# A transformer layer with eight experts on one core: values spread by ScalarE, TensorE's expert loop unrolled, final groups regrouped

## Chip, core and metric

The kernel runs on 1 core of one Trainium2 chip. The metric is the device time in microseconds (us) of one execution, the median over runs.

## What is computed

`x` is (4, 1024, 128) in f32: 4096 tokens of 128 channels, four sequences. The layer has two halves, each followed by a layernorm without weights. Cut to what matters:

```
q = silu(x @ Wq); k = silu(x @ Wk); v = x @ Wv          # 16 heads of 8 channels
q, k = rope(q), rope(k)
energy = (q . k) * tril(ones)                            # causal, no softmax
out = (energy . v) * sigmoid(x @ Wg1 @ Wg2)
out = layernorm(out) * ln_w + ln_b; x = layernorm(x + out @ Wo)

logits = x @ gate_w; top_v, top_i = top_k(logits, 2); top_p = softmax(top_v)
expert_out = sum over the two experts e of top_p * ((silu(x @ Wg[e]) * (x @ Wu[e])) @ Wd[e])   # 8 experts, inner 352
shared = (silu(x @ Sg) * (x @ Su)) @ Sd                  # inner 176
x = layernorm(x + expert_out + shared)
```

## The kernel before

The five engines (PE is TensorE, DVE VectorE, ACT ScalarE, POOL GpSimd, SP SyncE) each run their own hand-written program and meet at semaphores. `TILES` = 32 token tiles of `P` = 128.

**Attention steps.** Each engine loops over steps s (all unrolled); in one step every engine works on several tiles at different stages. Since there is no softmax, the attention is linear: tiles of 128 tokens add to a running state (`states`), and only the 64-token blocks next to the diagonal are computed as energies. The order of PE in a step is `bank_p(s)` (router logits L563 to L565, ranks, the transpose of x1 L585, the output projection L588), `proj(s+3)` (q, k and v of a tile, L476 and L480), `attend(s-1)` (L533, L534, L539), `energies(s)` (L507), `products_of(s)` (L519) and `turn(s+1)` (gate and transposes, L491 to L493). L533 waits for `products_masked`, which DVE raises at L951; L480 and L476 write the bank `b_in`.

L480 exists for the values' layout. `attend` wants v in a zero-padded form (`v_spread`) whose partitions are 64-token halves with alternate heads; L480 computes v once more by four 64x64 matmuls, placed so that the heads already sit in the partition half where they are wanted. ACT then copies twice (L755), each copy staying in its half.

In a step ACT does `squares` (L791), `x1T_hi` (L781), `keys_copy` (L772, L775), `silu_qk` (L743), `v_copy` (L749, L750, L755), `normalise` (L799, which writes x1 and releases PE's L585) and `queries_copy` (L766, which waits for PE's L493). DVE does the masks (L941), the masked products (L951), x1T's low half (L1003), the routing in two of four steps, rope's sum (L931), L973, L981, L961, L989, L996 and the cosine product (L923). POOL does `powers` (L1282, L1284), then, from the first ranked quad on, two scatters of x1 rows (L1290, each 128 rows of 528 bytes, to the rows of the chosen expert), the running state (L1269) and the sine product (L1255). Four tiles are a quad; a quad is routed and ranked together.

**Expert tiles.** After the steps come the shared expert (L605 to L622) and then 39 slot tiles of 256 rows (`SLOT_TILES`), each with one expert. SP loads the rows (L441), PE transposes them (L659), ACT and DVE split them into two f16 halves (L864, L1177), PE does gate and up (L674 to L676, 18 matmuls), ACT the silu (L872), DVE the product (L1189), PE the down matmuls (L690, 12 issues), ACT scales by the routing weight (L883), POOL scatters the 256 rows of the result to `ydram` (L1322, two scatters). `slot_steps` writes these programs: the first `peel` rounds of U = 4 tiles as straight code, the rest up to tile 35 as a hardware loop of four tiles a round, the last three tiles and the lagging stages as straight code again. PE, ACT, DVE and SP peel 2 rounds; POOL has its own loop.

**Tail.** A result row of `ydram` belongs to a token and a choice; `index_constants` gives the place. When the scatters of the real tiles have landed, SP loads both choices for 8 groups of 512 tokens (L451, 16 loads of 256 KB, 512 bytes a piece). Groups 0 to 2 (`SUMS_ON_DVE`) are added by DVE (L1220, L1222), the others by PE through identity matmuls (L721 to L725) into PSUM. DVE takes the moments (L1227, L1230), POOL adds epsilon and raises to -1/2 (L1336, L1339, behind its last scatters), `final_scale` on DVE makes the shift (L1208), one group behind the moments, and ACT normalises four tiles a group (L903); group 5 (`FINALS_ON_DVE`) is normalised by DVE (L1213). SP stores (L459).

## Time and profile before

| | |
|---|---|
| median of 3 runs | 459.8 us (456.75 to 463.84) |
| profiled execution | 455.66 us |
| its span, first to last instruction | 453.8 us |
| PE / DVE / ACT / POOL busy | 84% / 55% / 49% / 51% |
| mean granted clock of PE | 0.932 |

The profile is of one execution. "Granted clock" 1.00 is 2.4 GHz, 0.50 is 1.2 GHz. In a timeline row the brackets give how long the engine stood idle in front of it, and who released it; "issue" is time for which the profile shows no releaser, and "remote" or "another core or an unknown queue" a release whose sender it can't name. Matmuls are pipelined and their ends are modelled.

### The profile page before, as it was taken

The numbers are of one execution on the slowest core, as the hardware profiler recorded it, in microseconds if no ns is written. First come the engines' busy times: TensorE is split into PE (matmuls) and PEld (weight loads), VectorE is DVE, ScalarE is ACT, GpSimd is POOL, SyncE is SP. The second block draws the span as 40 slices with busy tenths as digits, with TensorE's granted clock in tenths as the row PEclk, the third lists the DMA queues.
The fourth block names the chain that finished last, engine by engine and source line by source line (L and its number), as shares of the span: only waits on it lengthen the run. The fifth ranks groups of instructions, "written<-read, shape, count | busy, mean of one in ns | idle before, by whom it ended". The sixth has DMA issues, their size and how long they took to land.

```text
span 453.8 us, 13321 instructions
## 1 busy us (share of the span) xinstructions
PE 380.3 (84%) x4434; PEld 291.2 (64%) x4435; DVE 247.5 (55%) x824; ACT 224.2 (49%) x797; POOL 230.1 (51%) x302
## 2 busy tenths in 40 slices
PE   4899998998879798886775989789998799999790
PEld 2467775665656565564443769778986788888540
DVE  1577995656656657656656644434433344443662
ACT  2668776465565657443311224445544345554353
POOL 3486636464664646656576003444553444455382
PEclk9999999796998969788888999999998999999896
DMA  8955001011111101000013312222221222221954
GB/s 233 292 149 147 15 16 31 25 32 32 33 32 32 38 21 38 25 20 32 19 52 93 78 38 71 55 66 72 70 70 47 59 65 70 65 71 46 305 168 120
DMA packets 43410, 33.38 MB, mean 74 GB/s; under 512 B 4784, under 2 KB 40816, under 8 KB 43216
## 3 DMA queue, kind: packets, MB, share of 16 engines
q1 hardware_dynamic: 38496, 23.19, 19.0%
q0 software_dynamic: 4544, 9.45, 6.4%
q8 instruction: 31, 0.51, 0.5%
q14 instruction: 19, 0.16, 0.1%
q10 hardware_dynamic: 320, 0.08, 0.1%
HBM read 21.16 MB, written 13.56 MB: 77 GB/s over the span
## 4 chain that ended last, share of the span: by engine, by line
PE 63%; DVE 10%; issue 9%; ACT 6%; another core or an unknown queue 5%; POOL 4%; SPq 1%; DMA 1%; DVEq 0%; ACTq 0%; POOLq 0%
PE b_p L690 9%; PE b_es L507 6%; PE b_es L674 4%; PE b_es L676 4%; PE b_es L519 4%; PE b_es L675 3%; PE b_in L476 3%; PE b_o L539 3%; PE b_o L533 2%; PE b_es L605 2%; DVE masked_energies L941 2%; ACT turns L766 2%; PE b_es L606 2%; PE b_es L607 2%
## 5 line engine op out<-in xcount | busy, mean ns | idle before, releaser
L1322 POOL DMA_INDIRECT ydram<-ffn_staged,slot_meta x78 | 75.1, 963 | 108.7 <-ACT ffn_staged L883 88.2
L1189 DVE TENSOR_TENSOR ffn_staged<-ffn_staged,b_es 128x256 f32<-128x256 f32 x79 | 32.5, 420 | 84.8 <-ACT ffn_staged L872 64.4
L1290 POOL DMA_INDIRECT rows<-x_rows,place x64 | 64.8, 1012 | 19.0 <-issue 16.7
L766 ACT ACTIVATE turns<-b_turn,const_sb 128x128 f32<-128x128 f32 x128 | 36.5, 368 | 55.6 <-PE b_turn L493 44.7
L690 PE MATMUL b_p<-w_down,ffn_staged 128*128 (+1 forms) x468 | 59.4, 277 | 0.9 <-ACT ffn_staged L883 0.9
L674 PE MATMUL b_es<-slots_T,w_hi 128*128 128x256 f16 x158 | 43.8, 277 | 18.0 <-DVE slots_T L1177 14.2
L690 PEld LDWEIGHTS b_p<-w_down,ffn_staged 128*128 128x128 f32 (+1 forms) x468 | 56.1, 193 | 1.2 <-issue 1.1
L941 DVE TENSOR_TENSOR masked_energies<-b_es,const_sb 128x512 f32<-128x512 f32 x64 | 41.6, 684 | 20.3 <-remote 19.4
L872 ACT ACTIVATE ffn_staged<-b_es 128x256 f32<-128x256 f32 x79 | 29.4, 383 | 34.8 <-PE b_es L676 22.4
L883 ACT ACTIVATE ffn_staged<-b_p,slot_meta 128x128 f32<-128x128 f32 x78 | 24.4, 365 | 42.2 <-PE b_p L690 42.2
L676 PE MATMUL b_es<-slots_T,w_lo 128*128 128x256 f16 x158 | 43.8, 277 | 0.0
L675 PE MATMUL b_es<-slots_T,w_hi 128*128 128x256 f16 x158 | 43.6, 276 | 0.0
L1282 POOL TENSOR_TENSOR var_eps<-stat,const_sb 128x2 f32<-128x2 f32 x33 | 6.9, 210 | 68.6 <-ACT squares_out L791 68.5
L507 PE MATMUL b_es<-turns 32*64 32x128 f32 x1024 | 36.4, 303 | 3.9 <-issue 3.1
L476 PE MATMUL b_in<-w_raw,xT_ring 128*128 128x384 f32 x64 | 29.4, 544 | 8.2 <-DMA ln_w_b<-in_ln 6.7
L799 ACT ACTIVATE x_rows<-x_plus,x_shift,rstd 128x256 f32<-128x256 f32 x32 | 19.2, 600 | 24.8 <-DVE x_shift L981 24.2
L1255 POOL TENSOR_TENSOR turned_qk<-qk,const_sb 128x256 f32<-128x256 f32 x32 | 24.4, 763 | 13.6 <-ACT qk L743 13.6
L674 PEld LDWEIGHTS b_es<-slots_T,w_hi 128*128 x158 | 15.4, 98 | 23.2 <-issue 21.1
L507 PEld LDWEIGHTS b_es<-turns 32*64 32x64 f32 x1024 | 20.2, 139 | 14.5 <-issue 11.6
L533 PE MATMUL b_o<-turns,states 128*128 128x128 f32 x56 | 14.1, 336 | 16.8 <-DVE products L951 16.6
L519 PE MATMUL b_es<-v_rows,roped 128*128 128x256 f32 x64 | 25.5, 484 | 0.0
L1284 POOL TENSOR_TENSOR rstd<-var_eps,const_sb 128x2 f32<-128x2 f32 x33 | 23.7, 717 | 2.6
(216 smaller groups left out, 933.1 us busy)
## 6 DMA issues: line engine op xcount, KB each, us to landing
ffn_staged<-rows SPq DMA_DIRECT2D x39, 132.0 KB
x_rows<-ydram SPq DMA_DIRECT2D x16, 256.0 KB, 4.4
xT_ring<-in_xT SPq DMA_DIRECT2D x32, 64.0 KB, 1.9
x_sb<-in_x SPq DMA_DIRECT2D x4, 512.0 KB, 6.3
out<-x_sb SPq DMA_DIRECT2D x8, 256.0 KB, 2.3
ffn_staged<-in_Wg SPq DMA_DIRECT2D x1, 1408.0 KB, 7.0
ffn_staged<-in_Wu SPq DMA_DIRECT2D x1, 1408.0 KB, 6.8
ydram<-ffn_staged,slot_meta POOLq DMA_INDIRECT x78
```

Of the source, the lines that this page charges most:

```text
L476: nc.tensor.matmul(b_in[:, 0:3 * P], x_t, w_raw[:, :], start=True, stop=True)
L507: mm = nc.tensor.matmul(b_es[H * h:H * h + H, g, P * c:P * c + P], keys[g], queries[g][:, 2 * h:2 * h + 2, H * c:H * c + H], start=True, s ...
L519: nc.tensor.matmul(products_ps, roped[:, k, P:2 * P], v_rows[:, k, :, :].rearrange("p a n -> p (a n)"), start=True, stop=True).then_inc(pr ...
L674: nc.tensor.matmul(o, w, slots_T[:, j % 2, 0, :], start=True, stop=False)
L675: nc.tensor.matmul(o, w, slots_T[:, j % 2, 1, :], start=False, stop=False)
L676: mm = nc.tensor.matmul(o, wlo, slots_T[:, j % 2, 0, :], start=False, stop=True)
L690: mm = nc.tensor.matmul(y_ps[:, b * P:(b + 1) * P], hidden_T[0:n, k % 2, c, b * P:(b + 1) * P], w_down_flat[0:n, bass.ds(e * (IC * P) + c ...
L766: nc.scalar.activation(turns[:, t % TR, j * P:(j + 1) * P], b_turn[:, P:2 * P], ACT.Copy, scale=C("spread")[:, j:j + 1])
L941: nc.vector.tensor_tensor(masked_energies[:, t % 2, 2 * r:2 * r + 2, :].rearrange("p c (b n) -> p c b n", n=H), b_es[:, 2 * r:2 * r + 2, 0 ...
L1189: ins = nc.vector.tensor_tensor(hidden_T[:, j % 2, c, :], silu_gate[:, j % 2, c, :], up_banks[j % 2][c][:, SLOTS:], ALU.mult)
L1290: nc.gpsimd.indirect_dma_start(out=rows, out_offset=bass.IndirectOffsetOnAxis(ap=place[:, t // R, c, t % R:t % R + 1], axis=0), in_=x1_row ...
L1322: nc.gpsimd.indirect_dma_start(out=ydram, out_offset=bass.IndirectOffsetOnAxis(ap=slot_meta[:, j, b, 0:1].bitcast(u32), axis=0), in_=scale ...
```

## The change

Six edits:

1. The values: `proj` drops L480 and `projected` rises with L476. `v_copy` fills `v_spread` from the ordinary v columns by four copies of 64 partitions and 64 columns in place of two of 128 columns; two of the four go from one half of the partitions to the other.
2. `slot_steps` on PE is called with `peel` = `SLOT_TILES // U` = 9, and then no hardware loop is made; ACT, DVE, SP and POOL keep theirs.
3. The result rows of a token stand at p * 32 + t instead of t * 128 + p in `ydram`, so that a partition's four tiles of a group are one piece of 2 KB in the loads of the tail.
4. The slot rows are loaded with two neighbouring rows per partition (one piece of 1056 bytes) instead of two rows 128 apart.
5. The tail: DVE adds groups 0 to 3, PE 4 to 7; DVE normalises group 6 instead of 5; `final_scale` runs two groups behind the moments instead of one.
6. POOL's second row scatter of a step stands behind the running state and the sine product.

```diff
-SUMS_ON_DVE = 3
-FINALS_ON_DVE = (5,)
+SUMS_ON_DVE = 4
+FINALS_ON_DVE = (6,)
...
-    pairs = (np.arange(TOP)[None, None, :] * TOKENS + np.arange(TILES)[None, :, None] * P + p).reshape(P, -1)
+    pairs = (np.arange(TOP)[None, None, :] * TOKENS + np.arange(TILES)[None, :, None] + p * TILES).reshape(P, -1)
...
-            with eng.Fori(peel, n // U) as i:
-                for j in range(U):
-                    body(i, j)
+            if peel < n // U:
+                with eng.Fori(peel, n // U) as i:
+                    for j in range(U):
+                        body(i, j)
...
-                sp.dma_start(slot_rows[:, j, :, :], rows[bass.ds(at, SLOTS), :].rearrange("(b p) w -> p b w", p=P)).then_inc(slots_loaded[j], 16)
+                sp.dma_start(slot_rows[:, j, :, :], rows[bass.ds(at, SLOTS), :].rearrange("(p b) w -> p b w", p=P)).then_inc(slots_loaded[j], 16)
...
-                    sp.dma_start(dst[:, FT * q:FT * q + FT, :], ydram[c * TOKENS + q * FT * P:c * TOKENS + (q + 1) * FT * P, :]
-                                 .rearrange("(t p) c -> p t c", p=P)).then_inc(results_loaded[q], 16)
+                    sp.dma_start(dst[:, FT * q:FT * q + FT, :], ydram[c * TOKENS:(c + 1) * TOKENS, :]
+                                 .rearrange("(p t) c -> p t c", p=P)[:, FT * q:FT * q + FT, :]).then_inc(results_loaded[q], 16)
...
-                nc.tensor.matmul(b_in[:, 0:3 * P], x_t, w_raw[:, :], start=True, stop=True)
-                for c in range(2):
-                    for h in range(2):
-                        w_half = w_raw[:, 2 * P:].rearrange("k (g h n) -> k g h n", g=4, h=2)[:, :, h, :]
-                        mm = nc.tensor.matmul(b_in[H * h:H * h + H, 3 * P + H * c:3 * P + H * c + H], x_t[:, H * c:H * c + H], w_half,
-                                              start=True, stop=True, tile_position=(0, H * h))
-                mm.then_inc(projected, 1)
+                nc.tensor.matmul(b_in[:, 0:3 * P], x_t, w_raw[:, :], start=True, stop=True).then_inc(projected, 1)
...
-            slot_steps(pe, experts, SLOT_TILES, 1, 2)
+            slot_steps(pe, experts, SLOT_TILES, 1, SLOT_TILES // U)
...
-                for h in range(2):
-                    spread = bass.AP(v_spread, offset=h * H * VR * 512 + (t % VR) * 512 + 2 * h * HD, ap=[[VR * 512, H], [64, 8], [32 + HD, 2], [1, HD]])
-                    ins = nc.scalar.activation(spread, b_in[H * h:H * h + H, 3 * P:4 * P].rearrange("q (a b d) -> q a b d", b=2, d=HD), ACT.Copy)
+                for c in range(2):
+                    for h in range(2):
+                        spread = bass.AP(v_spread, offset=h * H * VR * 512 + (t % VR) * 512 + 256 * c + 2 * h * HD, ap=[[VR * 512, H], [64, 4], [32 + HD, 2], [1, HD]])
+                        values = b_in[H * c:H * c + H, 2 * P:3 * P].rearrange("q (g h b d) -> q g h b d", h=2, b=2, d=HD)[:, :, h, :, :]
+                        ins = nc.scalar.activation(spread, values, ACT.Copy)
...
-                if q:
-                    final_scale(q - 1)
+                if q >= 2:
+                    final_scale(q - 2)
+            final_scale(FINALS - 2)
             final_scale(FINALS - 1)
...
                     scatter(first, 0)
-                    scatter(first, 1)
                 add_state(s - 1)
                 rope_sin(s + 3)
+                if first is not None:
+                    scatter(first, 1)
```

On PE, in an attention step, this stands between the output projection and attend. Before:

```order
L585 MATMUL b_p<-const_sb,x_rows 128x128
L588 MATMUL b_p<-rhs,gated_out 128x256
L476 MATMUL b_in<-w_raw,xT_ring 128x384
L480 MATMUL b_in<-w_raw,xT_ring 64x64 x4
L533 MATMUL b_o<-turns,states 128x128
L534 MATMUL b_o<-turns,products 128x64
```

and now:

```order
L580 MATMUL b_p<-const_sb,x_rows 128x128
L583 MATMUL b_p<-rhs,gated_out 128x256
L477 MATMUL b_in<-w_raw,xT_ring 128x384
L528 MATMUL b_o<-turns,states 128x128
L529 MATMUL b_o<-turns,products 128x64
```

The four 64x64 matmuls are gone, and L533 (now L528) follows the projection directly.

On PE, at the end of a round of four expert tiles, the last down matmuls, the branch and the loads of the next tiles' experts (`tile_list`) stood so before:

```order
L690 ISA
L690 MATMUL b_p<-w_down,ffn_staged 128x128 x4
L368 REGISTER_ALU
L368 COMPARE_AND_BRANCH
L663 TENSOR_LOAD tile_list
L663 ISA x2
```

and now, between one tile and the next:

```order
L685 ISA
L685 MATMUL b_p<-w_down,ffn_staged 128x128 x4
L658 TENSOR_LOAD tile_list
L658 ISA x2
L669 ISA
L669 MATMUL b_es<-slots_T,w_hi 128x256
```

The branch is gone; PE's program has 2209 rows where it had 1312.

On DVE, in the tail, groups 2 and 3 (sums L1220 and L1222, moments, then the shift of an earlier group) stood so before:

```order
L1208 SCALAR_TENSOR_TENSOR final_shift<-final_mean_var,final_inverse 128x4
L1220 TENSOR_TENSOR x_sb<-x_sb,x_rows 128x512
L1222 TENSOR_TENSOR x_sb<-x_sb,x_rows 128x512
L1227 BN_STATS final_parts<-x_sb 128x6 x4
L1230 BN_AGGR final_mean_var<-final_parts 128x2 x4
L1208 SCALAR_TENSOR_TENSOR final_shift<-final_mean_var,final_inverse 128x4
L1227 BN_STATS final_parts<-b_in 128x6 x4
```

and now:

```order
L1217 TENSOR_TENSOR x_sb<-x_sb,x_rows 128x512
L1219 TENSOR_TENSOR x_sb<-x_sb,x_rows 128x512
L1224 BN_STATS final_parts<-x_sb 128x6 x4
L1227 BN_AGGR final_mean_var<-final_parts 128x2 x4
L1205 SCALAR_TENSOR_TENSOR final_shift<-final_mean_var,final_inverse 128x4
L1217 TENSOR_TENSOR x_sb<-x_sb,x_rows 128x512
L1219 TENSOR_TENSOR x_sb<-x_sb,x_rows 128x512
```

The first shift, which waits for POOL, has moved behind group 2, and group 3 has two additions of its own.

## Rows read from the trace of the kernel before

**Rows 1.** The page: busy us, share, instructions; granted clock in 40 slices
```profile
PE 380.3 (84%) x4434; PEld 291.2 (64%) x4435; DVE 247.5 (55%) x824; ACT 224.2 (49%) x797; POOL 230.1 (51%) x302
...
PEclk9999999796998969788888999999998999999896
```

**Rows 2.** The chain that ended last, by engine
```profile
PE 63%; DVE 10%; issue 9%; ACT 6%; another core or an unknown queue 5%; POOL 4%; SPq 1%; DMA 1%; DVEq 0%; ACTq 0%; POOLq 0%
```

**Rows 3.** Stretches: us, PE, PEld, DVE, ACT, POOL busy (instructions), clock, DMA, GB/s
```profile
100.00:120.00 20.00, 17.11 (x206) 11.47 (x205) 11.70 (x42) 10.04 (x42) 10.18 (x15) 0.83 0.11 32
...
320.00:340.00 20.00, 19.42 (x176) 17.94 (x175) 8.43 (x26) 10.48 (x33) 10.04 (x11) 1.00 0.28 73
```

**Rows 4.** Timeline of PE, two clean attention steps: start, us, engine, line
```profile
49.00 0.81 PE L476 MATMUL b_in<-w_raw,xT_ring 128*128 128x384 f32 x2
49.74 0.45 PE L480 MATMUL b_in<-w_raw,xT_ring 128*64 128x64 f32 x8
50.15 0.49 PE L533 MATMUL b_o<-turns,states 128*128 128x128 f32 x2
...
53.58 0.81 PE L476 MATMUL b_in<-w_raw,xT_ring 128*128 128x384 f32 x2
...
55.20 0.49 PE L533 MATMUL b_o<-turns,states 128*128 128x128 f32 x2 [0.44 <-DVE products L951]
```

**Rows 5.** Timeline of PE, starts of L476 in a disturbed quad
```profile
129.30 0.49 PE L476 MATMUL b_in<-w_raw,xT_ring 128*128 128x384 f32 x1
...
139.57 0.49 PE L476 MATMUL b_in<-w_raw,xT_ring 128*128 128x384 f32 x1
...
156.13 0.49 PE L476 MATMUL b_in<-w_raw,xT_ring 128*128 128x384 f32 x1
```

**Rows 6.** Timeline, all engines, the same quad's first step
```profile
130.49 1.29 DVE L941 TENSOR_TENSOR masked_energies<-b_es,const_sb 128x512 f32<-128x512 f32 x2 [1.62 <-remote]
...
132.16 0.49 PE L533 MATMUL b_o<-turns,states 128*128 128x128 f32 x2 [1.57 <-DVE products L951]
```

**Rows 7.** Groups of ACT by line: busy us, mean ns, idle before, releasers
```profile
L766 ACT ACTIVATE turns<-b_turn,const_sb 128x128 f32<-128x128 f32 x128 | 36.5, 368 | 55.6 <-PE b_turn L493 44.7 <-remote 10.8
L755 ACT ACTIVATE v_spread<-b_in 64x128 f32<-64x128 f32 x64 | 17.8, 278 | 0.4
```

**Rows 8.** POOL's timeline in that step; last, a row of the waits
```profile
132.06 0.20 POOL L1282 TENSOR_TENSOR var_eps<-stat,const_sb 128x2 f32<-128x2 f32 x1 [0.94 <-ACT squares_out L791]
...
DVE roped L931 <- POOL turned_qk L1255: 1.4, 2, 0.7
```

**Rows 9.** Timeline of PE, first matmul of tiles 2, 3, 11 and 12
```profile
274.57 0.27 PE L674 MATMUL b_es<-slots_T,w_hi 128*128 128x256 f16 x1
...
278.10 0.27 PE L674 MATMUL b_es<-slots_T,w_hi 128*128 128x256 f16 x1
...
311.43 0.28 PE L674 MATMUL b_es<-slots_T,w_hi 128*128 128x256 f16 x1
...
315.94 0.28 PE L674 MATMUL b_es<-slots_T,w_hi 128*128 128x256 f16 x1 [0.83 <-issue]
```

**Rows 10.** Timeline, the tail
```profile
434.85 0.16 DVE L1208 SCALAR_TENSOR_TENSOR final_shift<-final_mean_var,final_inverse 128x4 f32<-128x4 f32 x1 [4.10 <-POOL final_inverse L1339]
434.93 0.68 DVE L1220 TENSOR_TENSOR x_sb<-x_sb,x_rows 128x512 f32<-128x512 f32 x1
...
437.49 0.89 DVE L1227 BATCH_NORM_STATS2 final_parts<-b_in 128x6 f32<-128x128 f32 x4
...
437.61 0.49 ACT L903 ACTIVATE x_sb<-x_sb,final_shift,final_inverse 128x128 f32<-128x128 f32 x1 [0.91 <-DVE final_shift L1208]
...
440.25 0.89 DVE L1227 BATCH_NORM_STATS2 final_parts<-b_turn 128x6 f32<-128x128 f32 x4
...
446.85 1.50 ACT L903 ACTIVATE x_sb<-b_es,final_shift,final_inverse 128x128 f32<-128x128 f32 x4
```

**Rows 11.** DMA issues of the result loads: KB each, us to landing
```profile
x_rows<-ydram SPq DMA_DIRECT2D x16, 256.0 KB, 4.4
```

More of the change, by code:

```diff
@@ L231, in build @@
         y_ps = b_p[:, 0:SLOTS]
-        sum_banks = [None] * SUMS_ON_DVE + [b_in[:, :], b_es[:, 3, :], b_turn[:, :], b_o[:, :], b_es[:, 0, :]]
+        sum_banks = [None] * SUMS_ON_DVE + [b_in[:, :], b_es[:, 3, :], b_turn[:, :], b_o[:, :]]
         up_banks = [(b_es[:, 0, :], b_es[:, 1, :], b_es[:, 2, :]), (b_es[:, 3, :], b_turn[:, :], b_o[:, :])]
```

## The prediction

> **What bounds the kernel now.** I read the page first. PE is busy 84% of the span and no other engine over 55%, and the granted clock is nearly full up to about 68 us and again through most of the second half, with patches of 0.6 to 0.8 between [rows 1]. The chain of waits then puts 63% of the span on PE, 10% on DVE, 6% on ACT and 4% on POOL, and a noticeable 5% on a releaser that the profile can't name [rows 2]. The table by stretch shows two regimes: in the attention steps (about 18 to 216 us) PE, DVE, ACT and POOL are all half busy or more and the clock drops to 0.83; in the expert tiles (267 to 430 us) PE has 19.4 of 20 us at full clock when nothing stops it [rows 3]. So the expert stage is PE-bound, the attention stage is a ring of engines with PE the heaviest, and the tail after 430 us belongs to POOL, DVE and ACT.
>
> **A clean attention step** lasts 4.6 us: L476 starts at 49.00 and at 53.58. In it L480, the four small matmuls that the change removes, holds PE from 49.74 to 50.15, 0.41 us. At 55.20 the next L533 started 0.44 us late because DVE's masked products were not ready [rows 4]. That is the warning of this stage: PE and the ring through ACT, POOL and DVE have nearly the same period, so that work taken off PE is in part turned into waiting at L533.
>
> **A disturbed quad.** Routing adds work to DVE in two steps of every four. One such quad runs from 129.30 to 156.13, 26.8 us where four clean steps would be 18.4; its first step alone takes 10.3 [rows 5]. What happens there: DVE's masks, which wait for PE's energies, start only at 130.49, after 1.62 us that the trace puts down to a releaser it can't name, DVE's products come late, PE idles 1.57 us at L533 [rows 6], and then the clock goes to half: 0.83 in the mean of the stretch 100 to 120 us [rows 3] is some 7 us at 1.2 GHz. This comes five times (steps that start at 73, 101, 129, 156 and 183 us; the one at 129 is in the rows). The excess is 26.8 - 18.4 = 8.4 us each.
>
> **The change part by part**
>
> *Values by ACT, PE's side.* 32 steps lose 0.41 us of PE: 13.1 us if PE were the limit everywhere. I counted the steps by what stands in front of L533: 16 start it right behind L480, as the one at 50.15, the half-clock steps among them; there the saving is real: 16 x 0.41 = 6.6 us. In the other 16, as at 55.20, PE already waits for DVE, and the wait grows by what was removed: 0.
>
> *Values by ACT, ACT's side.* Two copies of 64x128 become four of 64x64. One now takes 278 ns [rows 7]; halving the columns can't make it dearer, nor, by this row, cheaper than half. Four cost 4 x 139 to 4 x 278 ns, so the step gains from 0.0 to 0.56 us of ACT. I take 0.33 us, nearer to the upper end since short copies are mostly fixed cost. It is hidden: ACT idles 55.6 us in front of L766, over 1.7 us a step [rows 7]. Queued behind the copies is normalise (L799), for which PE's transpose L585 waits; when that is tight, PE comes 0.33 us later where it has just become 0.41 us earlier. Were nothing hidden, 32 x 0.56 = 17.9 us would be lost. I subtract 0.6 us for the tight steps. Attention: -6.0 us, with ends -13.1 and +4.8 (17.9 - 13.1).
>
> *POOL's second row scatter behind the rotary product.* The same five instructions per step in another order. The sine product comes earlier by one scatter, the second scatter later by the two operations it now follows; nobody waits for either (DVE waited for the sine product twice in the whole run, 1.4 us together), and POOL itself stood idle for 0.94 us before its next step in the disturbed quad [rows 8]. Only POOL's next powers stand behind it, and their start does not move. Gain 0; if the cover were gone, one swap could cost at most the 0.94 us.
>
> *The expert loop on PE, unrolled.* Twenty-eight tiles in seven rounds become straight code. A tile in straight code takes 3.53 us (tile 2 starts at 274.57, tile 3 at 278.10). Tile 11 starts at 311.43 and tile 12, the first of a round, at 315.94: 4.51, an excess of 0.98, of which 0.83 is idle in front of it [rows 9]. Of the eight crossings, entry and exit included, the entry costs 0.35 and the exit 0.16 in the same reading; the six between lie at 0.73 to 0.98, and I count them with the 0.83: 0.35 + 6 x 0.83 + 0.16 = 5.5 us. The straight tiles show no such idle, and ACT and DVE, which keep their loops, branch in front of their first silu and product, where they wait anyway. Bounds: -6.6 (8 x 0.83) and, if the new code stalls as often as the branches do, 0. No stall of new code is dearer in the rows than that 0.83 us.
>
> *The slot rows as (p b).* Fewer and longer pieces for 39 loads that PE never waits for. Gain 0.
>
> *The tail.* At 434.85 DVE had waited 4.10 us for POOL, which was busy with its last scatters; the new order lets DVE sum and measure group 2 in that hole. Then DVE still does group 3, now with two additions (as group 2 took: 434.93 to 437.49, 2.56 us), and four groups out of PSUM (two took 437.49 to 440.25, 1.38 us each): done at 434.93 + 2.56 + 4 x 1.38 = 443.0 [rows 10], well before ACT has worked off its groups. So ACT becomes the limit: it normalises seven groups at 1.50 us, the second of them from 437.6: 437.6 + 6 x 1.50 = 446.6 against 446.85 + 1.50 = 448.35 before [rows 10]. Gain 1.7 us, bounds 0 and 3.0.
>
> *Results in rows of 2 KB.* A load takes 4.4 us from issue to landing [rows 11], and all 16 are over before DVE wants the last group, so shorter ones are hidden: 0. The other side is that a scatter now writes rows 16 KB apart, which no row shows; if that or the new pieces made it slower, the last group could be late by one load at most: +4.4.
>
> **Sum.** -6.0 - 5.5 - 1.7 = -13.2 us. The profiled execution took 455.66 us (a span of 453.8 and 1.9 around it): 442.5. The median of the three runs, 459.8, lies 4.1 above it, so I forecast 446.6, and with every term at its end, between 437.1 (459.8 - 13.1 - 6.6 - 3.0) and 469.9 (459.8 + 4.8 + 0.9 + 4.4).
>
> **The rivals**
>
> *A. The ring sets the attention and little is saved.* L533 waits for DVE throughout, so that the attention gains 0, and half of the 5.5 us of the round crossings comes back as waits for ACT and DVE, which still branch. For it: the 0.44 us idle already seen. Against: the steps that start L533 at once. Left are 1.7 + 2.8 = 4.5 us: 455.3.
>
> *B. Fewer disturbed quads.* PE has a little more room before the routing step, DVE's products are in time, and two of the five falls of the clock don't come: 2 x 8.4 = 16.8 us more, 429.8. For it: the fall follows an idle of 1.57 us [rows 6] that is built from lateness. Against: the unnamed releaser is not explained by PE's load.
>
> *C. Slower: more falls of the clock.* The eleven steps before 73 us run without one [rows 1]. With 0.41 us less work and the same ring, PE idles in each of them, and the clock may fall there too. Each fall costs 8.4 us; two use up the whole gain, three make 446.6 + 25.2 = 471.8. Against: the step at 53.58 idled 0.44 us and nothing followed [rows 4]. The Trainium skill ("TensorE: Matmul & The Clock Gate", The HAM clock gate) says that the clock is granted by how busy the array has lately been, and is throttled by default; taking work off PE where something else sets the pace is then a risk, and it speaks for C.
>
> **How the numbers follow.** Forecast 0.42 (440 to 453), A 0.30, B 0.14, C 0.14. I count a change of over 2% (9.2 us) as what a measurement of this kernel tells from none. Faster by that, below 450.6: 0.42 x 0.85 + 0.14 + 0.30 x 0.1 = 0.53. Slower, above 469: about 0.10. The rest, 0.37. The range of 8 in 10 takes in A, most of what lies between B and the forecast, and the milder half of C: 432 to 466.
>
> **What would show it.** Right: no L480 in PE's rows and L533 starting 0.4 us earlier in the steps that had no idle before it; ACT's four copies under 1.1 us with an idle still in front of L766; tiles 12, 16, 20, 24, 28, 32 at 3.53 us; the last group on ACT right behind the one before it, and the last scale no longer waited for. Wrong: a clean step still at 4.6 us in most places (A); full-clock steps where a disturbed quad stood (B); half-clock stretches before 73 us or more than five of them (C); idle rows by "issue" inside the unrolled tiles, which would take the loop's 5.5 us away.

## The result, and the profile after it

The changed kernel takes 424.8 us (median of 10 runs, 421.9 to 427.0) against 457.2 us before (10 runs, 451.8 to 463.8): a ratio of 0.934, 95% interval 0.929 to 0.938. It is 32 us faster where 13 had been forecast, and lies below the forecast's range. In some executions a kernel's clock is lower and its time some per cent longer; every ratio in this document compares the undisturbed ones alone, so that it isn't always the quotient of the medians beside it. The profiled execution took 423.18 us, a span of 421.3 against 453.8. The page after, with the rows that answer to [rows 1]:

```profile
PE 344.1 (82%) x4172; PEld 271.9 (65%) x4172; DVE 257.0 (61%) x826; ACT 234.9 (56%) x861; POOL 232.8 (55%) x302
...
PEclk9999999999898989999999999999999999989996
```

and the chain of waits, which answers to [rows 2]:

```profile
PE 52%; DVE 15%; ACT 12%; issue 10%; another core or an unknown queue 4%; POOL 3%; SPq 1%; DMA 1%; DVEq 0%; ACTq 0%; POOLq 0%
```

PE does 36 us less work, far more than the removed matmuls of some 13 us, and the patches of low clock in the first half have shrunk. At half clock a matmul is booked longer (those of the energies take 416 ns instead of 268), so lost clock counts as work; up to tile 0 the mean granted clock rose from 0.91 to 0.97. So the first thing to ask is where in time the 32 us fell. Cut at the first matmul of expert tile 0 and of expert tile 38, the last:

| stretch | before | after | difference |
|---|---|---|---|
| start to tile 0 (attention, shared expert) | 267.6 | 237.9 | -29.6 |
| tile 0 to tile 38 | 154.2 | 156.0 | +1.8 |
| tile 38 to the end of the span | 32.1 | 27.4 | -4.7 |

The unrolled loop, forecast at -5.5, stands in the middle row, and that row grew. Nearly everything came ahead of it. The starts of L477 in PE's timeline after, the answer to [rows 5], one quad and the step that follows:

```profile
99.91 0.81 PE L477 MATMUL b_in<-w_raw,xT_ring 128*128 128x384 f32 x2
...
107.14 1.49 PE L477 MATMUL b_in<-w_raw,xT_ring 128*128 128x384 f32 x2
...
112.79 0.81 PE L477 MATMUL b_in<-w_raw,xT_ring 128*128 128x384 f32 x2
...
117.65 0.81 PE L477 MATMUL b_in<-w_raw,xT_ring 128*128 128x384 f32 x2
...
122.74 0.81 PE L477 MATMUL b_in<-w_raw,xT_ring 128*128 128x384 f32 x2
```

A quad now takes 22.8 us instead of 26.8. A clean step, though, is not shorter but longer, 5.05 us instead of 4.58. Two rows of PE after that answer to [rows 4]:

```profile
52.80 0.81 PE L477 MATMUL b_in<-w_raw,xT_ring 128*128 128x384 f32 x2
...
54.43 0.49 PE L528 MATMUL b_o<-turns,states 128*128 128x128 f32 x2 [0.82 <-DVE products L948]
...
57.85 0.81 PE L477 MATMUL b_in<-w_raw,xT_ring 128*128 128x384 f32 x2
```

L528 waits 0.82 for DVE's products where L533 had waited 0.44: the removed 0.41 us came back as waiting. Up to step 15 the two kernels are within a microsecond of each other (L477 of that step at 72.31, L476 at 73.06); by step 31 the changed one is 20.7 us ahead (162.29 against 182.98). The other 8.9 of the 29.6 us come between there and tile 0. In the runs below that stretch takes 81.0 to 84.6 us with the scatters in their old order and 73.7 to 79.7 with the second one moved, and no run takes it apart further.

What changed in the quads shows in the groups by line between 60 and 180 us, first of before, then of after (after the bars: busy us, mean ns; idle before them, and what ended it):

```profile
L941 DVE TENSOR_TENSOR masked_energies<-b_es,const_sb 128x512 f32<-128x512 f32 x36 | 23.5, 686 | 13.9 <-remote 13.1 <-PE b_es L519 0.8
L766 ACT ACTIVATE turns<-b_turn,const_sb 128x128 f32<-128x128 f32 x72 | 20.5, 368 | 37.4 <-PE b_turn L493 29.5 <-remote 7.9
```

```profile
L938 DVE TENSOR_TENSOR masked_energies<-b_es,const_sb 128x512 f32<-128x512 f32 x44 | 28.2, 680 | 0.5 <-PE b_es L502 0.5
L763 ACT ACTIVATE turns<-b_turn,const_sb 128x128 f32<-128x128 f32 x88 | 25.2, 369 | 8.9 <-PE b_turn L488 8.4
```

The idle time put down to a releaser that the trace can't name ("remote") is gone. The prediction had seen one of these waits [rows 6] and passed over it. Both engines wait there for results of PE. Here is the first of them in the kernel before, with everything around it (timeline, step 14 into 15):

```profile
70.81 0.69 PE L507 MATMUL b_es<-turns 32*64 32x128 f32 x32
...
71.11 1.20 POOL L1290 DMA_INDIRECT rows<-x_rows,place  x1 [0.21 <-issue]
...
71.43 0.70 PE L519 MATMUL b_es<-v_rows,roped 128*128 128x256 f32 x2
...
72.30 0.27 PE L493 MATMUL b_turn<-const_sb,roped 128*128 128x128 f32 x1
...
72.62 0.95 POOL L1290 DMA_INDIRECT rows<-x_rows,place  x1 [0.30 <-issue]
...
74.00 1.29 DVE L941 TENSOR_TENSOR masked_energies<-b_es,const_sb 128x512 f32<-128x512 f32 x2 [1.69 <-remote]
...
74.10 1.14 ACT L766 ACTIVATE turns<-b_turn,const_sb 128x128 f32<-128x128 f32 x4 [2.04 <-remote]
```

By their rows PE's energies (L507) are through at 71.5 and its turned tile (L493) at 72.6, yet DVE and ACT both get them at 74.0 and 74.1, 0.43 and 0.53 us after POOL's second scatter has ended at 73.57. That is no accident of one step. Of the 20 late releases of DVE up to 211 us, every one comes 0.43 to 0.60 us after the end of the second of two scatters that stand 0.3 us apart. Before the first scatter there is none. The expert stage of the changed kernel has the same sight in tile 21, where two pairs of scatters follow each other closely:

```profile
317.84 0.96 POOL L1321 DMA_INDIRECT ydram<-ffn_staged,slot_meta  x1 [1.98 <-ACT ffn_staged L880]
...
319.11 0.96 POOL L1321 DMA_INDIRECT ydram<-ffn_staged,slot_meta  x1 [0.30 <-issue]
...
320.65 0.96 POOL L1321 DMA_INDIRECT ydram<-ffn_staged,slot_meta  x1 [0.58 <-issue]
...
320.73 0.38 ACT L869 ACTIVATE ffn_staged<-b_es 128x256 f32<-128x256 f32 x1 [0.83 <-PE b_es L671]
...
321.92 0.96 POOL L1321 DMA_INDIRECT ydram<-ffn_staged,slot_meta  x1 [0.30 <-issue]
322.88 0.38 ACT L869 ACTIVATE ffn_staged<-b_turn 128x256 f32<-128x256 f32 x1 [1.77 <-remote]
```

Here the release comes just as the second scatter ends, and the tile takes 5.9 us instead of 3.53. Ten tiles of the changed kernel take 4.9 us or more; before it were six.

A reader may ask how PE's rows can look undisturbed while its results are late. The Trainium skill ("Perfetto Trace Analysis", Tensor Engine Instruction) says that a matmul's recorded start is that of its operand fetch and its end an estimate, while the semaphore is set only once PSUM has acknowledged the write. The rows above agree with it: starts in step, signals 1.5 to 2.5 us late.

The trace also records when each semaphore was raised, and that shows more than the consumers' waits do. Of the 23 sets of energies between 60 and 215 us, 14 end by their rows during a scatter or within 0.2 us of one in the kernel before, and all 14 are signalled 1.88 to 2.73 us late; the other nine at most 0.08 us. In the changed kernel 17 of 23 end so, now with a single scatter, and all 17 are still 1.00 to 1.41 us late, 0.16 to 0.46 us after that scatter's end; the other six at most 0.08. So one scatter already holds the energies up. A second one that follows in 0.30 us starts before the first one's hold is over, and the delay is about twice as long. The change took away that second half; what is left, DVE and ACT cover with other work: in front of the masks and the turns no unnamed wait is left. Not every result of PE is held: in the changed kernel all eight projections that end so are signalled at once.

### The profile page after: what moved, and what is told of

Its sections match the earlier page's. It is cut to its first block, busy times and chain, and to the rows that moved or that the text cites. A ratio compares the mean times of both kernels' runs of the same rounds, so it can differ in the third digit from the quotient of the medians.

```text
span 421.3 us, 12763 instructions
## 1 busy us (share of the span) xinstructions
PE 344.1 (82%) x4172; PEld 271.9 (65%) x4172; DVE 257.0 (61%) x826; ACT 234.9 (56%) x861; POOL 232.8 (55%) x302
## 4 chain that ended last, share of the span: by engine, by line
PE 52%; DVE 15%; ACT 12%; issue 10%; another core or an unknown queue 4%; POOL 3%; SPq 1%; DMA 1%; DVEq 0%; ACTq 0%; POOLq 0%
PE b_p L685 10%; PE b_es L671 5%; PE b_es L669 5%; PE b_es L670 4%; DVE masked_energies L938 4%; PE b_es L502 3%; PE b_in L477 3%; PE b_es L514 3%; ACT turns L763 3%; PE b_o L534 2%; ACT x_sb L900 2%; ACT ffn_staged L869 2%; PE b_o L528 2%; PE b_in L654 2%
## 5 line engine op out<-in xcount | busy, mean ns | idle before, releaser
L1288 POOL DMA_INDIRECT rows<-x_rows,place x64 | 66.5, 1038 | 14.0 <-issue 13.6
L669 PE MATMUL b_es<-slots_T,w_hi 128*128 128x256 f16 x158 | 44.8, 284 | 18.7 <-DVE slots_T L1174 17.7
L763 ACT ACTIVATE turns<-b_turn,const_sb 128x128 f32<-128x128 f32 x128 | 36.6, 369 | 16.0 <-PE b_turn L488 15.4
L670 PE MATMUL b_es<-slots_T,w_hi 128*128 128x256 f16 x158 | 44.5, 282 | 0.0
L477 PE MATMUL b_in<-w_raw,xT_ring 128*128 128x384 f32 x64 | 30.5, 563 | 9.1 <-DMA ln_w_b<-in_ln 6.6
L1253 POOL TENSOR_TENSOR turned_qk<-qk,const_sb 128x256 f32<-128x256 f32 x32 | 26.5, 828 | 13.3 <-ACT qk L738 13.3
L752 ACT ACTIVATE v_spread<-b_in 64x64 f32<-64x64 f32 x128 | 28.4, 222 | 1.1
L528 PEld LDWEIGHTS b_o<-turns,states 128*128 128x128 f32 x56 | 9.1, 197 | 30.7 <-DVE products L948 27.6
L920 DVE TENSOR_TENSOR roped<-qk,const_sb 128x256 f32<-128x256 f32 x32 | 23.4, 732 | 6.1 <-ACT qk L738 6.1
L528 PE MATMUL b_o<-turns,states 128*128 128x128 f32 x56 | 13.7, 327 | 15.5 <-DVE products L948 14.2
L502 PE MATMUL b_es<-turns 32*64 32x128 f32 x1024 | 25.0, 287 | 1.4 <-issue 0.6
```

The source lines that it names most:

```text
L477: nc.tensor.matmul(b_in[:, 0:3 * P], x_t, w_raw[:, :], start=True, stop=True).then_inc(projected, 1)
L502: mm = nc.tensor.matmul(b_es[H * h:H * h + H, g, P * c:P * c + P], keys[g], queries[g][:, 2 * h:2 * h + 2, H * c:H * c + H], start=True, s ...
L669: nc.tensor.matmul(o, w, slots_T[:, j % 2, 0, :], start=True, stop=False)
L670: nc.tensor.matmul(o, w, slots_T[:, j % 2, 1, :], start=False, stop=False)
L763: nc.scalar.activation(turns[:, t % TR, j * P:(j + 1) * P], b_turn[:, P:2 * P], ACT.Copy, scale=C("spread")[:, j:j + 1])
L1288: nc.gpsimd.indirect_dma_start(out=rows, out_offset=bass.IndirectOffsetOnAxis(ap=place[:, t // R, c, t % R:t % R + 1], axis=0), in_=x1_row ...
```

## The experiments

Theory P, formed from these rows: POOL's two scatters, one right behind the other, hold PE's results up. The change took them apart by moving the second one, and that is where the gain comes from. My first theory, though, was another one: that the removed matmuls were what had let the clock fall. The first four runs were made to test that.

All times are medians. The kernel before was run again beside each group of runs; its medians there were 467.1, 460.3, 461.8 and 457.4 us (454 to 478 over all), so the ratio stands beside each time. The two columns on tiles are of one profiled execution each.

### Each edit alone

`v_only` is before with the values by ACT:

```diff
-                nc.tensor.matmul(b_in[:, 0:3 * P], x_t, w_raw[:, :], start=True, stop=True)
...
-                mm.then_inc(projected, 1)
+                nc.tensor.matmul(b_in[:, 0:3 * P], x_t, w_raw[:, :], start=True, stop=True).then_inc(projected, 1)
```

and the four copies of the change. `s_only` is before with the scatter moved:

```diff
                     scatter(first, 0)
-                    scatter(first, 1)
                 add_state(s - 1)
                 rope_sin(s + 3)
+                if first is not None:
+                    scatter(first, 1)
```

`vs` has both, and `loop_only` is before with PE's expert loop unrolled, `slot_steps(pe, experts, SLOT_TILES, 1, SLOT_TILES // U)`, and nothing else.

> The kernel before with one part of the change: values by ACT, four copies of 64x64, no small matmuls behind the projection. Theory (the matmuls removed are what let the clock fall in the quads): the quads shrink from about 26.8 to about 22.7 us and step 31's projection starts 15 to 21 us earlier, so the time falls by 18 to 28 us, to about 430 to 440. Rival (POOL's order did it, and the matmuls give only their own 0.41 us a step): at most 7 us are gained, about 450, and the five quads still take 26 to 27 us.

> The kernel before with POOL's second row scatter behind the rotary product and nothing else. Theory: within 3 us of before, about 457, and the quads still take 26 to 27 us. Rival (POOL's order did it): 10 us or more faster, below 447, with quads near 23 us.

> Both edits of the attention stage, nothing else. Theory: the same as with the values alone, within 3 us. Rival (the two act only together): clearly under both single ones, near 430. In both cases step 31's projection starts near 162 us, as in the changed kernel.

> The kernel before with PE's expert loop unrolled and nothing else. Theory (what the crossings give comes back as late releases, as the changed kernel's first to last tile take 156.0 us against 154.2): within 3 us of before, with ten or so tiles of 5 us or more instead of seven. Rival (the forecast's term): 5.5 us faster, with no more slow tiles than before.

| run | us | ratio to before (95%) | tile 0 starts | tile 0 to 38 |
|---|---|---|---|---|
| v_only | 449.4 | 0.974 (0.951 to 0.998) | 263.1 | 158.4 |
| s_only | 435.3 | 0.942 (0.926 to 0.959) | 243.8 | 161.0 |
| vs | 432.5 | 0.943 (0.922 to 0.964) | 241.9 | 158.1 |
| loop_only | 459.9 | 1.009 (1.002 to 1.016) | 269.1 | 160.9 |

My first theory fell: the values alone bring tile 0 forward by 4.5 us, POOL's swap alone by 23.7, and both together by 25.7. By the ratios the swap alone is worth 26 us, both together 26, and the values alone anything from 1 to 23 us, so that `v_only` can't price them. The idle rows of `s_only`, 60 to 180 us, look like those of the changed kernel although PE still does its small matmuls:

```profile
L941 DVE TENSOR_TENSOR masked_energies<-b_es,const_sb 128x512 f32<-128x512 f32 x46 | 29.4, 680 | 0.6 <-PE b_es L507 0.5
L766 ACT ACTIVATE turns<-b_turn,const_sb 128x128 f32<-128x128 f32 x90 | 25.7, 367 | 13.7 <-PE b_turn L493 13.4
```

The same step as above in `s_only`. The second scatter is gone from 72.6, ACT gets its tile 0.45 us after the start of PE's last matmul, and DVE is busy until after its masks are due (its rotary product L923, with POOL's work beside it, takes 1.21 us instead of 0.42):

```profile
72.39 1.20 POOL L1290 DMA_INDIRECT rows<-x_rows,place  x1 [0.21 <-PE b_o L539]
...
73.17 1.21 DVE L923 TENSOR_TENSOR roped<-qk,const_sb 128x256 f32<-128x256 f32 x1
...
73.58 0.27 PE L493 MATMUL b_turn<-const_sb,roped 128*128 128x128 f32 x1
73.62 0.47 POOL L1269 TENSOR_TENSOR states<-states,products 128x128 f32<-128x128 f32 x1
...
74.03 1.14 ACT L766 ACTIVATE turns<-b_turn,const_sb 128x128 f32<-128x128 f32 x4 [0.68 <-PE b_turn L493]
74.03 0.93 POOL L1255 TENSOR_TENSOR turned_qk<-qk,const_sb 128x256 f32<-128x256 f32 x1
...
75.13 1.01 POOL L1290 DMA_INDIRECT rows<-x_rows,place  x1 [0.16 <-issue]
```

`loop_only` gained nothing, a little worse than the kernel before if anything: nine tiles of 4.9 us or more instead of six. That count moves by itself, though: the six kernels here with the loop rolled up and no power between the result scatters have 6 to 10 such tiles and take 154.2 to 161.0 us from tile 0 to 38, the four with it unrolled 9 or 10 and 156.0 to 160.9.

### Is it the pair, and which thing about it

`gap_pair` is before in its own order with a small power between the two row scatters; `pair_late` is before with both scatters moved; `ffn_gap` is the changed kernel with the power between the result scatters of the expert tiles; `no_swap` is the changed kernel with the row scatters together again.

```diff
# gap_pair
                     scatter(first, 0)
+                    nc.gpsimd.tensor_tensor(spare[:, first, :], C("small")[:, 0:2], C("small")[:, 2:3].broadcast_to([P, 2]), ALU.pow)
                     scatter(first, 1)
# pair_late
-                if first is not None:
-                    scatter(first, 0)
-                    scatter(first, 1)
                 add_state(s - 1)
                 rope_sin(s + 3)
+                if first is not None:
+                    scatter(first, 0)
+                    scatter(first, 1)
# ffn_gap
                 for b in range(2):
+                    if b:
+                        pool.wait_ge(paced[j], n)
+                        nc.gpsimd.tensor_tensor(spare[:, j, :], C("small")[:, 0:2], C("small")[:, 2:3].broadcast_to([P, 2]), ALU.pow).then_inc(paced[j], 1)
                     nc.gpsimd.indirect_dma_start(out=ydram, out_offset=bass.IndirectOffsetOnAxis(ap=slot_meta[:, j, b, 0:1].bitcast(u32), axis=0),
...
+            for j in range(U):
+                nc.gpsimd.memset(spare[:, j, :], 0.0).then_inc(paced[j], 1)
```

> The kernel before with both row scatters of a step, still one right behind the other (0.30 us apart), behind the state sum and the rotary product. Theory P (two scatters back to back hold PE's results up until about 0.5 us after the second one ends, wherever the pair stands): late releases that the trace can't name are still there in front of DVE's masks and ACT's turns, about 15 to 20 of them, each about 0.5 us behind the end of a second scatter, and the time stays near that of before (over 445). Rival C (the state sum and the rotary product came too late behind two scatters, an ordinary wait): both come earlier still than with one scatter ahead of them, so the time is as with the swap alone, about 435 or less.

> The kernel before in its own order, scatter, scatter, state sum, rotary product, with one small power (128x2, 0.72 us, into cells that nobody reads) put between the two scatters. The state sum and the product come 0.7 us later than before. Theory P: the late releases go and the time falls to about 435 to 445. Rival C: the time does not fall, 457 or more.

> The changed kernel with the same small power (0.72 us) between the two result scatters of each expert tile, 39 of them, in POOL's idle time. Theory P: the ten or so expert tiles of 5 us and more become tiles of 3.53 us, so up to 20 us go, about 405 to 415. Rival E (the slow tiles have a cause of their own, the scatters only stand near them): within 3 us of the changed kernel, 424.8, with the slow tiles still there.

> The changed kernel with its two row scatters back to back again, ahead of the state sum. Theory P: the late releases come back and with them 10 to 20 us, 435 to 445. Rival (with the values on ACT there is room enough, so that POOL's order no longer matters): within 3 us of 424.8.

| run | us | ratio to before (95%) | tile 0 starts | tile 0 to 38 |
|---|---|---|---|---|
| gap_pair | 432.4 | 0.945 (0.936 to 0.953) | 245.2 | 156.9 |
| pair_late | 424.6 | 0.932 (0.921 to 0.943) | 226.9 | 156.3 |
| no_swap | 448.8 | 0.980 (0.969 to 0.991) | 265.3 | 156.2 |
| ffn_gap | 403.0 | 0.884 (0.877 to 0.891) | 235.8 | 134.9 |

`gap_pair` settles the mechanism against the ordinary reading. It makes the state sum and the rotary product 0.7 us later and adds 0.7 us of work to every step, and still it is as fast as the swap. So it isn't that those two came too late. `no_swap` prices the swap within the change at 24 us (21 by the ratios), its late releases are back (17 in front of DVE by 209 us), and its granted clock up to tile 0 is 0.90 again. It lies 4 us above what was expected of it, `gap_pair` and `ffn_gap` 2 to 3 below.

`pair_late` was a miss for P as I had put it, "wherever the pair stands". The two scatters stand 0.3 us apart, there is no late release in the attention steps, and its quads are the shortest of all (93.26 to 113.28, 20.0 us). By the semaphores, 22 of its 23 sets of energies end clear of any scatter and are signalled at once; the one that doesn't is 1.34 us late. What holds PE's results up is not a pair as such but a scatter that is under way when PE's energies end, and the second of a pair makes that longer. Its rows in one step:

```profile
76.93 1.06 POOL L1290 DMA_INDIRECT rows<-x_rows,place  x1 [0.18 <-issue]
...
77.66 1.28 DVE L941 TENSOR_TENSOR masked_energies<-b_es,const_sb 128x512 f32<-128x512 f32 x2
78.06 0.81 PE L476 MATMUL b_in<-w_raw,xT_ring 128*128 128x384 f32 x2
78.29 0.96 POOL L1290 DMA_INDIRECT rows<-x_rows,place  x1 [0.30 <-issue]
```

The first scatter starts 0.73 us before the masks, the second when they are already under way.

`ffn_gap` is the strongest run. Two stretches over the expert tiles, of the changed kernel and of `ffn_gap` (us, then busy us of PE, weight loads, DVE, ACT and POOL with instructions, clock, DMA share, GB/s):

```profile
237.00:393.00 156.00, 138.23 (x1205) 126.28 (x1204) 62.11 (x188) 73.31 (x224) 69.11 (x72) 0.98 0.22 62
```

```profile
235.00:370.00 135.00, 132.31 (x1198) 124.03 (x1199) 64.10 (x189) 76.72 (x224) 96.37 (x107) 1.00 0.23 71
```

The same matmuls in 135 us instead of 156, PE busy 98% of the time; 37 of the 38 tiles take 3.5 to 3.6 us, one 4.4. An operation that computes nothing anyone reads makes the kernel 22 us faster, with POOL's time up by 27 us.

### Controls, and the sizes of the other terms

`ffn_shift` puts the same power ahead of both result scatters, `ffn_short` replaces it by a sum of 128x2. `late_and_gap` joins `ffn_gap` with the late pair of row scatters, and `spaced_all` adds powers to the row scatters and to the last sixteen. The other four take one part of the change out of `ffn_gap`, where no slow tiles cover it.

```diff
# ffn_shift
-                    if b:
+                    if b == 0:
# ffn_short
-                        nc.gpsimd.tensor_tensor(spare[:, j, :], C("small")[:, 0:2], C("small")[:, 2:3].broadcast_to([P, 2]), ALU.pow).then_inc(paced[j], 1)
+                        nc.gpsimd.tensor_tensor(spare[:, j, :], C("small")[:, 0:2], C("small")[:, 0:2], ALU.add).then_inc(paced[j], 1)
# gap_loop
-            slot_steps(pe, experts, SLOT_TILES, 1, SLOT_TILES // U)
+            slot_steps(pe, experts, SLOT_TILES, 1, 2)
# spaced_all, against late_and_gap
                     scatter(first, 0)
+                    space(first, 0)
                     scatter(first, 1)
...
-                scatter(t, 0); scatter(t, 1)
+                scatter(t, 0); space(t, 0); scatter(t, 1); space(t, 1)
```

> Control to the power between the result scatters (403.0 us): the same power stands ahead of both scatters of a tile, so that the pair is 0.7 us later but still back to back. Theory P (being back to back is what counts): ten or so slow tiles and about 425 us. Rival S (any shift of the pair against PE helps): 410 or less, few slow tiles.

> The kernel with the operation between the two result scatters, but a sum of 128x2 (an add of this form took 0.19 us on POOL) in place of the power of 0.72 us. Theory T (the scatters must stand apart in time): most slow tiles come back, 412 to 424. Rival I (any other instruction between the two scatters does it): 403 as with the power.

> The kernel with the power between the result scatters, and both row scatters of a step behind the state sum and the rotary product. If the attention's gain (435 to 425 us between the swap alone and both scatters late) and the expert stage's (425 to 403) are of different stages they add: about 393 us. Rival (with the values on ACT the attention no longer gains from the late pair, or the late releases come back there): 403 or more.

> The kernel with both row scatters late and the power between the result scatters (400.3 us), and now a power also between the two row scatters of each step and behind every scatter of the sixteen that are issued after the last step. Theory T: the last unnamed late releases (4 to 8 us each, in the shared expert's stage) go, and the time falls by 2 to 8 us, to about 392 to 398. Rival: the shared stage is held by the routing, and the longer queue of scatters makes its end later by up to 16 times 0.8 us: 400 or more.

> The kernel with the power between the result scatters, with PE's expert loop rolled up again. With no slow tiles to cover it, the unrolling is worth what the crossings showed: 5.5 us as forecast, so 408 to 409. Rival (the crossings were never worth that, which is why the loop alone gained nothing): within 2 us of 403.

> The kernel with the power between the result scatters, with the values spread by PE's eight small matmuls again. The forecast's term for the values was 6.0 us: 409. Rival A of the forecast (the ring sets the attention, nothing is saved): 403 to 404.

> The kernel with the power between the result scatters, with the old shares of the tail (three groups summed by DVE, group 5 normalised by DVE, scale one group behind). The forecast's term for the tail was 1.7 us: 404.7. Bounds 403.0 to 406.0.

> The kernel with the power between the result scatters, with the old layouts of the results in memory and of the slot rows. The forecast's term was 0: 403.0. The result loads took 6.7 us to land in the changed kernel against 4.4 before, so with the old layout the last group may come up to 2.3 us earlier: 400.7 to 403.

| run | us | ratio to before (95%) | tile 0 starts | tile 0 to 38 |
|---|---|---|---|---|
| ffn_shift | 411.0 | 0.899 (0.886 to 0.913) | 240.5 | 139.3 |
| ffn_short | 425.7 | 0.929 (0.921 to 0.936) | 237.6 | 157.1 |
| late_and_gap | 400.3 | 0.873 (0.854 to 0.892) | 229.8 | 135.3 |
| spaced_all | 403.8 | 0.884 (0.879 to 0.889) | 234.5 | 134.4 |
| gap_loop | 412.3 | 0.897 (0.884 to 0.910) | 244.2 | 140.2 |
| gap_small_matmuls | 405.9 | 0.887 (0.876 to 0.898) | 237.4 | 135.4 |
| gap_old_tail | 405.2 | 0.887 (0.882 to 0.892) | 236.7 | 134.9 |
| gap_old_layout | 403.9 | 0.884 (0.879 to 0.889) | 237.1 | 134.8 |

`ffn_short` says that another instruction between the scatters is not enough. POOL's rows there, with the sum at 254.31, and ACT's late releases:

```profile
253.32 0.96 POOL L1326 DMA_INDIRECT ydram<-ffn_staged,slot_meta  x1 [0.30 <-issue]
254.31 0.21 POOL L1325 TENSOR_TENSOR spare<-const_sb 128x2 f32<-128x2 f32 x1
254.68 0.99 POOL L1326 DMA_INDIRECT ydram<-ffn_staged,slot_meta  x1 [0.16 <-issue]
254.92 0.38 ACT L871 ACTIVATE ffn_staged<-b_es 128x256 f32<-128x256 f32 x1 [1.74 <-remote]
256.36 0.38 ACT L871 ACTIVATE ffn_staged<-b_es 128x256 f32<-128x256 f32 x1 [1.06 <-remote]
```

Within the pair the gap grew only from 0.30 to 0.40 us, and nine tiles are slow. In `ffn_gap` it is 0.94 (301.82 + 0.96 to 303.72):

```profile
301.82 0.96 POOL L1326 DMA_INDIRECT ydram<-ffn_staged,slot_meta  x1 [0.60 <-issue]
302.31 0.38 ACT L871 ACTIVATE ffn_staged<-b_es 128x256 f32<-128x256 f32 x1 [0.27 <-issue]
302.81 0.72 POOL L1325 TENSOR_TENSOR spare<-const_sb 128x2 f32<-128x2 f32 x1
303.67 0.27 PE L671 MATMUL b_es<-slots_T,w_hi 128*128 128x256 f16 x1
303.72 1.03 POOL L1326 DMA_INDIRECT ydram<-ffn_staged,slot_meta  x1 [0.20 <-issue]
```

`ffn_shift` says that the distance within a pair is not all. Its scatters stand 0.30 us apart, and yet no tile takes over 4.1 us; the tiles take 3.67 us on average instead of 3.55, which costs 4.5 us up to tile 38. (The rest of its 8 us against `ffn_gap` lies ahead of tile 0, where the two programs are the same.) Both rivals were half right.

The place in the tile is not all either. Four of the slow tiles of the changed kernel (4, 12, 17, 21) have a second scatter that starts 2.6 to 2.9 us into the tile; but tiles 2 and 14, with the second at 2.85 as well, took 3.53. What tells them apart is what stood ahead of the pair. In the slow four the pair before it ended only 0.30 to 0.81 us earlier, so that four scatters come in one train; ahead of tile 14's pair lie 2.42 us, and tile 2 has the first pair of all. This holds in all 18 traces. They have 85 tiles of 4.9 us or more: 66 hold the last scatter of such a train of four, with no gap in it over 0.83 us, and the other 19 come right behind one of these. Six trains more made no such tile (five of their tiles took 4.2 to 4.8 us, one 3.55). The eight kernels with a power have none of either: the power opens 0.94 us in every pair, or in `ffn_shift` ahead of every pair, and cuts the train into twos, where the sum of `ffn_short` does not. This was read from the traces afterwards, and no run was made for it; which unit the scatters and PE's results share stays open.

`late_and_gap` is the fastest kernel here by its median, 400.3 us, but only 2.7 under `ffn_gap` where I had expected 10, and the intervals overlap; in the profiled executions tile 0 starts 6.0 us earlier. `spaced_all` missed. The unnamed waits of DVE and ACT are all gone, and tile 0 starts 4.7 us later than in `late_and_gap` all the same. The rival's longer queue of scatters behind the last step can be only a part of that: step 31 already starts 3.2 us later (157.33 against 154.09), in steps where POOL has a power more to do.

The loop's term is real once nothing covers it. In `gap_loop` PE idles at six of the crossings for 0.59 to 0.64 us "by issue", and the expert tiles take 140.2 us against 134.9, 5.3 more. By the medians it is 9.3; the rest lies ahead of tile 0, where the two programs are the same, and I don't charge it to the loop.

```profile
303.62 0.28 PE L671 MATMUL b_es<-slots_T,w_hi 128*128 128x256 f16 x1 [0.59 <-issue]
```

## Why the prediction was wrong

**The step that failed** is POOL's second row scatter, "Gain 0; if the cover were gone, one swap could cost at most the 0.94 us". The swap was worth about 24 us: 23.7 us up to tile 0 on its own, and 24 us by undoing it in the changed kernel. The argument asked only who waits for the two operations that were moved and found nobody, which was true. It did not ask what the scatter itself disturbs: the term was put at nothing because nobody waits for POOL, while two scatters in a row kept DVE and ACT from results that PE's rows show as done. The rows were there: the 1.62 us "remote" in front of DVE [rows 6] and the 5% of the chain with no name [rows 2]. The second scatter of that step had ended 0.53 us ahead of 130.49 and was not looked for.

**Rival B** named the right stretch, but its cause, "PE has a little more room before the routing step", was not it: with that room and without the swap (`no_swap`) the kernel takes 448.8. Its sentence against itself, that the unnamed releaser is not explained by PE's load, was the better part. The falls of the clock did go, and more than two: the prediction counted five, but ahead of tile 0 the trace before has nine stretches at half clock, 47.6 us together, and the one after four, 13.6 us together.

**Values by ACT**, forecast at -6.0: no gain that can be told. By the medians `gap_small_matmuls` is 2.9 us slower than `ffn_gap`, with intervals that overlap. Step 31 starts there at 162.09, and at 161.34 to 164.59 in the seven traces that have the change's attention steps as they are; with the swap alone it starts at 164.93 without and at 165.51 with the values on ACT, with the late pair at 153.90 and 154.09. The ring took the forecast's gain, as rival A said of this stage. The clean step of 5.05 us with 0.82 us of waiting shows where it went. The copies now take 222 ns each instead of 278, so a step gains 0.33 us of ACT, which is what was forecast, and ACT still idles 16.0 us in front of L763.

**The loop**, forecast at -5.5: the size was right (5.3 us between `gap_loop` and `ffn_gap`) and the sum was not. Without the power the slow tiles cover it: six before, nine in `loop_only`, ten in the changed kernel, whose stretch is 1.8 us longer than before. The bound took 0.83 us as the dearest stall that new code could meet; the slow tiles are no stalls of the code, and cost 2.3 us each. How many of them a kernel has varies with more than the loop, so that these runs don't show the unrolling to make them.

**The tail**, forecast at -1.7: 2.2 us in `gap_old_tail`. From tile 38 to the end of the span the traces with the old tail take 30.0 to 32.1 us, those with the new one 27.4 to 30.3, 1.6 us apart in the mean, about the forecast; the 4.7 us of the first table are the two extremes. ACT is the limit as forecast, six groups without a pause from 407.74 on. Here are the last two on ACT, which answer to the last row of [rows 10]:

```profile
413.74 1.50 ACT L900 ACTIVATE x_sb<-b_es,final_shift,final_inverse 128x128 f32<-128x128 f32 x4
...
415.11 1.51 ACT L900 ACTIVATE x_sb<-b_o,final_shift,final_inverse 128x128 f32<-128x128 f32 x4
```

**The layouts**, forecast at 0: 403.9 with the old ones against 403.0, no difference that can be told. A result load takes longer to land (6.7 us, [rows 11] had 4.4), and it is hidden, as forecast.

**Rival C** didn't come. The slices of the page up to 105 us are all at full clock, where before they fell from the eighth on [rows 1]. Over 60 to 180 us the granted clock in stretches of 20 us averages 0.96 after and 0.90 before, so the clock rose with the gain rather than paying for it.

**What is left over.** The swap with 24 us and the tail with 2 leave some 6 of the 32 us without a term of their own. Single executions of the same attention program start tile 0 anywhere from 235.8 to 244.2 us, so the runs can't place them.

## What to carry to other kernels

An idle time that the trace can't name is a term of the sum, not noise: list every such wait with what all the other engines and queues did in the microsecond ahead of it, and a partner that is always there will show itself. Where POOL issues indirect DMAs in pairs while PE works, put something between them or move them off the end of PE's work, and try it also where POOL is idle much of the time. And size each edit against a base in which the larger disturbance is gone; `loop_only` alone would have said that the loop is worth nothing.

## What the hardware showed that I had not expected

- A scatter of POOL holds up results of PE. Energies that end during a single one, or within 0.2 us of it, are signalled 1.00 to 1.41 us late, and where two stand 0.30 us apart 1.88 to 2.73 us; with no scatter near, at most 0.08 us. The releases in front of DVE come 0.43 to 0.60 us after the second one's end in the attention steps, those in front of ACT between 0.1 us before and 1.0 us after it in most of the expert tiles.
- It depends on where a scatter falls against PE and on which result it is: with the pair behind the rotary product no mask or turn of the attention steps waited for a releaser without a name, and in the changed kernel no projection was late.
- In the expert stage trains of four scatters, no gap in them over 0.83 us, go with the slow tiles. With 0.40 us within each pair nine tiles of 38 are slow, with 0.94 us none, at 425.7 and 403.0 us.
- The end of a scatter's row is not the end of its transfer. The Trainium skill ("Perfetto Trace Analysis", DMA Instruction — SWDGE (GPSIMD)) says that it is the moment at which the last descriptor has been written, and the transfer goes on behind it. Releases 0.5 us after that end would suit a cause in the transfer or its signals as well as one in the writing of the descriptors; no run here tells them apart.
